# A deformable-convolution kernel: half of the units of the upper and lower taps interpolated in 64x64 TensorE tiles

## What was changed

In the upper and lower taps the units with an odd number (two of each tap's four) now also go as sixteen 64x64 products; both halves of the pixels read the same six rows of the feature map there, where the middle taps read rows one apart. Everything else stays.

```diff
@@ -1005,19 +1005,20 @@
                         pe.wait_ge(prod_s, steps * i + l + 1)
                         first, count = reach(s, slow)
                         ky = s // GP % 3 - 1
-                        if not slow and ky == 0:
+                        narrow = not slow and (ky == 0 or s % 2 == 1)
+                        if narrow:
                             pe.sem_inc(spare, 1)
                         for t in range(TILES):
                             for h in range(2):
                                 own = slice(h * W, (h + 1) * W)
                                 at = lambda px: ps_s[px, l % 3, h, t, 0:count * CPG].rearrange("p (r c) -> p r c", c=CPG)
-                                if slow or ky != 0:
+                                if not narrow:
                                     r0 = first + (0 if slow else t)
                                     ins = nc.tensor.matmul(at(slice(0, C)), tent[own, l % TENTS, t * 128:(t + 1) * 128],
                                                            fx[own, j, r0:r0 + count, g:g + CPG], start=True, stop=True)
                                     continue
                                 for odd in range(2):
-                                    px, r0 = slice(odd * W, (odd + 1) * W), odd + t
+                                    px, r0 = slice(odd * W, (odd + 1) * W), first + t + (odd if ky == 0 else 0)
                                     ins = nc.tensor.matmul(at(px), tent[own, l % TENTS, t * 128 + odd * W:t * 128 + (odd + 1) * W],
                                                            fx[own, j, r0:r0 + count, g:g + CPG], start=True, stop=True)
                         ins.then_inc(s_ps, 1)
```

## The computation

```python
def _deform_conv_v2(x, off_y, off_x, mask, w, b):
    py = hh + ky + off_y
    px = ww + kx + off_x
    y0 = jnp.floor(py); x0 = jnp.floor(px); ly = py - y0; lx = px - x0
    ...
    val = (v00 * w00 + v01 * w01 + v10 * w10 + v11 * w11) * mask[:, :, None]
    wr = w.reshape(w.shape[0], DG, cpg, K)
    return jnp.einsum('bgckhw,ogck->bohw', val, wr) + b[None, :, None, None]
...
feat_up = jax.image.resize(feat_s, (B, feat_s.shape[1], H, W), method='bilinear')
out = _deform_conv_v2(feat_up, off_y, off_x, mask, w_dcn, b_dcn)
return jax.nn.relu(out) + feat_arm
```

## Baseline

| | before |
|---|---|
| median of 3 runs | 8424.68 us (8409.76 to 8430.2) |
| profiled execution, own time | 8421.88 us |
| its span in the trace | 8420.2 us |
| PE busy, whole span | 6818.4 us (81%), 64497 matmuls |
| DVE busy, whole span | 6545.9 us (78%) |
| ACT / POOL busy, whole span | 4916.5 us (58%) / 5257.6 us (62%) |
| eight-matmul units (L1016): matmul records, busy | 24576, 1747.8 us |
| sixteen-matmul units (L1021): matmul records, busy | 24576, 675.1 us |
| products of VectorE (L1188), idle before them | 183.2 us and 213.9 us, of which 167.1 and 117.6 ended by L1016 |
| mean granted TensorE clock | 0.888 of full speed |

### Profiler output for the unedited kernel

One profiled execution on the slowest core, in us unless ns is written; L12 is line 12 of the kernel. 1 busy time (PEld: TensorE's weight loads), 2 busy tenths in 40 slices (PEclk: granted clock), 3 DMA queues, 4 the chain that ended last, 5 costly groups with the idle time before them and its releaser, 6 DMA issues. The chain is left out here.

```text
span 8420.2 us, 204128 instructions
## 1 busy us (share of the span) xinstructions
PE 6818.4 (81%) x64497; PEld 4389.7 (52%) x64497; DVE 6545.9 (78%) x14322; ACT 4916.5 (58%) x9503; POOL 5257.6 (62%) x6384
## 2 busy tenths in 40 slices
PE   6799979999999999999999786777777777777770
PEld 2488867776777776777666674222222222222220
DVE  7677779998888898898889654777777777777773
ACT  3222288998888888898888421444444444444441
POOL 1100067777777777777777511777777777777770
PEclk8899989999999999999999897888888888888885
DMA  5422288887878788887878565777777777777778
GB/s 212 143 70 70 68 185 191 192 194 182 192 184 191 187 191 191 191 197 184 190 183 191 169 202 156 228 232 228 231 227 231 229 230 229 230 229 230 230 222 325
DMA packets 650014, 1650.43 MB, mean 196 GB/s; under 512 B 77197, under 2 KB 85471, under 8 KB 638815
## 3 DMA queue, kind: packets, MB, share of 16 engines
q1 hardware_dynamic: 404719, 819.38, 39.2%
q0 software_dynamic: 216688, 769.14, 30.0%
q10 hardware_dynamic: 27648, 50.34, 1.7%
HBM read 1425.35 MB, written 213.22 MB: 195 GB/s over the span
## 5 line engine op out<-in xcount | busy, mean ns | idle before, releaser
L1749 POOL DMA_INDIRECT f_got<-columns,f_index x2312 | 2273.5, 983 | 763.2 <-issue 748.0
L1826 DVE SCALAR_TENSOR_TENSOR f_samp<-f_got,f_wts,f_samp 128x128 f32<-128x128 f32 x6912 | 1973.2, 348 | 629.1 <-ACT f_samp L1683 426.1
L939 POOL TENSOR_TENSOR s_prodp<-s_prodp 128x384 f32<-128x384 f32 (+1 forms) x2048 | 1493.6, 729 | 690.2 <-DVE s_prodp L1188 463.5
L1016 PEld LDWEIGHTS s_ps_s<-s_fx,s_tent 64*128 64x128 f32 x24576 | 1573.7, 200 | 555.1 <-issue 306.8
L1016 PE MATMUL s_ps_s<-s_fx,s_tent 64*128 64x96 f32 x24576 | 1747.8, 292 | 124.6 <-issue 60.9
L1075 ACT ACTIVATE s_dist<-s_px,s_jcol 128x512 f32<-128x512 f32 x2304 | 1633.4, 709 | 43.2 <-issue 30.0
L1080 ACT ACTIVATE s_tent<-s_dist 128x512 f32<-128x512 f32 x2304 | 1429.5, 621 | 159.0 <-PE s_ps_s L1016 104.7
L1683 ACT ACTIVATE f_samp<-f_got,f_wts 128x128 f32<-128x128 f32 x2312 | 738.2, 390 | 1176.1 <-DMA f_got<-columns,f_index 1142.1
L1188 DVE TENSOR_TENSOR s_prod<-s_ps_s,s_roww 128x768 f32<-128x768 f32 x1280 | 1200.4, 949 | 183.2 <-PE s_ps_s L1016 167.1
L1201 DVE TENSOR_REDUCE s_samp<-s_prod 128x128 f32<-128x768 f32 x1280 | 1206.0, 943 | 0.0
L1188 DVE TENSOR_TENSOR s_prodp<-s_ps_s,s_roww 128x768 f32<-128x768 f32 x1024 | 972.5, 950 | 213.9 <-PE s_ps_s L1016 117.6
(11 more groups left out here) (211 smaller groups left out, 7540.4 us busy)
## 6 DMA issues: line engine op xcount, KB each, us to landing
s_px<-px_pos SPq DMA_DIRECT2D x1152, 512.0 KB, 6.6
f_got<-columns,f_index POOLq DMA_INDIRECT x2312, 3.8
columns<-n_turned POOLq DMA_DIRECT2D x32, 1024.0 KB, 19.6
o_win<-off SPq DMA_DIRECT2D x66, 330.0 KB, 3.0
f_win<-h SPq DMA_DIRECT2D x65, 330.0 KB, 5.5
s_fx<-fx SPq DMA_DIRECT2D x128, 160.0 KB, 7.2
f_y<-y SPq DMA_DIRECT2D x64, 320.0 KB, 4.5
ym_pos<-o_ym POOLq DMA_DIRECT2D x65, 288.0 KB, 2.4
```

The source lines that it names most:

```text
L939: nc.gpsimd.tensor_tensor(row(to, wide), row(to, wide), row(by, wide), ALU.add).then_inc(add_s, 1)
L1016: ins = nc.tensor.matmul(at(slice(0, C)), tent[own, l % TENTS, t * 128:(t + 1) * 128], fx[own, j, r0:r0 + count, g:g + CPG], start=True, s ...
L1749: pool.indirect_dma_start(got[:, g, t], None, table, bass.IndirectOffsetOnAxis(index[:, j, q:q + 1], 1)).then_inc(got_ld[g], 16)
L1826: ins = nc.vector.scalar_tensor_tensor(out, src, w, out, ALU.mult, ALU.add)
```

## Timing with the edit

The kernel now needs 0.73% more time.

| | before | after |
|---|---|---|
| median | 8424.68 us (5 runs, 8409.76 to 8443.22) | 8488.9 us (5 runs, 8469.99 to 8501.0) |
| ratio to before | | 1.0073, 95% interval 1.0052 to 1.0095 |
| profiled execution / its span | 8421.88 / 8420.2 us | 8499.96 / 8498.3 us |
| PE busy, whole span | 6818.4 us | 6729.8 us |
| sampling phase, first to last TensorE record | 3631.8 us | 3714.2 us |

The account below looks back on a forecast made before the run. No engine alone was taken to set the sampling phase's pace: TensorE's time is partly on the path, VectorE's is the floor. 8425 - 40 (saving) + 20 (instruction stops) = 8405 us, range 8310 to 8510.

Parts of the forecast that it names:

- the saving of work: TensorE's interpolation in the sampling phase: 768 wide units made narrow save 0.08 us a pair, 61 us of TensorE's time.
- how much of it shows: Sampling phase: about 40 of TensorE's 61 us saved reach the end time, as VectorE and ScalarE are close behind.
- their sum of -20 us: Whole kernel: 40 us gained and 20 us given back, 8425 - 40 + 20 = 8405 us.
- the third step: TensorE's instruction fetch in the sampling phase: 23% more instructions raise stops from 2 to 2.3 us a strip, costing 20 us.
- The prediction's alternative: Sampling phase: stops outgrow the stream and the clock falls, 96 us lost against 40, 8480 us; chance of slower 0.35.
- floor of 50.3 us a strip: Sampling phase: VectorE's busy time of 50.3 us in a strip of 56 us was taken as the lower limit.

## Afterwards

### Why the time rose where a small gain was predicted

The prediction had four steps: the saving of work, how much of it shows, what the longer instruction stream costs, and their sum of -20 us. Measured was +64 us (8424.68 to 8488.9 us, ratio 1.0073, 1.0052 to 1.0095).

**The main cause** lies in the third step: TensorE ran out of instructions more often. The change sends 24,576 more matmul and weight-load records, 23% more in the phase. They come by DMA in 16 KB blocks, one for each 256 instructions (549 packets instead of 453), while loads of the x positions, 512 KB each, keep DMA about 80% busy. The time in which the interpolation's matmuls waited for nothing that the profile shows rose from 141.9 to 354.5 us. Two things show that these stops are missing instructions:

- All 145 stops of over 0.9 us in mid-unit end 1.2 to 1.8 us after the end of an instruction packet; of all moments of the phase 9% do.
- 121 of them share their load with a stop of another image, and the 31 such places lie 120 to 123 loads or a multiple of that apart; with their matmuls and the semaphore instructions between them that fits a block.

With the position loads nearly taken away the same idle time was 6.0 us in the kernel before and 35.2 in the changed one, and the changed kernel was no longer slower (8304.4 against 8313.0 us). So the longer stream under these loads cost 64 + 9 = about 73 us of the end time, by the medians.

**The step that failed** is the size of that term. The prediction named the mechanism, took the stops to be 2 us a strip (a 64th of the phase), and let them grow to 2.3, no faster than the stream, which gave 20 us. The stops were 141.9/64 = 2.2 us a strip before and 354.5/64 = 5.5 after, 213 us more in all, of which the 73 us reached the end time. They grow much faster than the stream, as this series of kernels shows, which differ only in which units are cut into 64x64 products (the first reads shifted rows in the middle taps; each ratio is to the kernel before, run beside it):

| units narrow | matmul records | instruction packets | issue idle, interpolation | ratio of times |
|---|---|---|---|---|
| none | 52,209 | 357 | 26.3 us | 0.995 |
| middle taps (before) | 64,497 | 453 | 141.9 us | 1 |
| and every second other unit (the change) | 76,785 | 549 | 354.5 us | 1.0073 |
| middle and upper taps whole | 76,785 | 549 | 413.7 us | 1.0164 |
| all | 89,073 | 645 | 712.7 us | 1.0419 |

From none to middle taps, to the change, to all, each step of 12,288 matmuls adds more than the one before: 116, 213 and 358 us. What grows is mostly the number of stops. Those of over 0.9 us are 15, 71, 145 and 292 in these four, of 3.0, 2.2, 2.1 and 2.4 us in the mean.

The prediction's alternative was that the stops grow faster than the stream and the clock falls after them, with 8480 us. Its first half is what happened. The clock's part was small with the change: its mean over 1100 to 4700 us was 0.94 in both kernels (0.95 and 0.93 from 3000 to 4000 us), and only with whole taps or all units narrow did it fall clearly, to 0.92 and 0.91.

**The saving of work** was sized about right. The estimate was 0.08 us for a pair of a wide and a narrow unit instead of two wide ones, 61 us in all, where the busy means of the two unit types would give 200. The trace after has 1.89 us for such a pair where 1.88 was forecast, and TensorE's busy time in the phase fell by 67 us (by 110 us where the position loads were thin). What parts 61 from 200 us is in part the second change of shape that a mixed pair has: about 0.1 us for each of 768 pairs, some 80 us as an estimate. The rest wasn't resolved. The Trainium skill ("TensorEngine Tiling (Array Packing)", "Key Properties") says that a change of tiling mode drains TensorE; the gaps of this trace agree, with 0.12 us from 64x64 to 64x128 loads and 0.10 us from there to 128x128.

**How much of it shows** was probably overrated, 40 of 61 us. With thin position loads, and so almost without stops, 111 us less work gave 8.6 us: TensorE's transposes waited 203.7 instead of 171.8 us for GpSimd's sums, and its interpolation 49.8 instead of 35.5 us for VectorE. The prediction looked at VectorE and ScalarE as the next limits and left out GpSimd, whose sum of a tap's last unit stands ahead of the transposes in TensorE's order. Its floor of 50.3 us a strip, VectorE's busy time, was out of reach: in the kernel before with thin position loads the phase still took 3536.1/64 = 55.3 us a strip, against 3631.8/64 = 56.7 with full ones. With full loads the transposes wait far less for GpSimd (43.0 and 18.0 us), so what the saving gives there wasn't measured by itself. Conversely a kernel without any 64x64 product, with 58 us more TensorE work than before, was 0.5% faster (0.9931 to 0.9969).

### What to carry to other kernels

- Before cutting matmuls into smaller concurrent tiles, look for stops in mid-group with no releaser in the rows of before: if they end at a fixed time after an instruction packet, the instruction stream is a resource already, and each further instruction can cost more than the last. Here doubling the instructions of a third of the units cost 73 us and won 9, as the two kernels with thin position loads part them.
- Don't let a small stall term grow in proportion to its cause: here 23% more instructions brought 2.5 times the stop time (354.5 against 141.9 us). Widen the range on that side.
- The load that starves the stream need not be its own: the cure can lie in the other DMA traffic. With the position loads nearly taken away the kernel before took 8313.0 instead of 8425.5 us.

### What the runs showed of the hardware

- TensorE restarts 1.3 to 1.7 us after the end of the packet with its next instruction block, in the kernel before as in the three kernels with full position loads and a longer stream (medians 1.47 to 1.53 us).
- The stops of the changed kernel stand at block ends: the places that several images share are 120 to 123 loads, or a multiple, apart, and every 24,576 further records bring 96 packets of 16 KB, 256 records each.
- A stream of 2.0 MB in 1000 us is small beside 190 GB/s of total DMA traffic, and still TensorE stalls on it: not its bandwidth but when each 16 KB block lands decides. With position loads thin, at 35 GB/s and a DMA share of 0.12 even 2.54 MB in 1000 us ran with 35.2 us of stops in the whole kernel.
- Right after a stop of 1.90 us the granted clock fell to its lower level (0.50 from 3230 to 3236 us): sixteen weight loads of a 64x128 unit took 1.78 us instead of 0.97.
